# All low-half subtractions of the expert layers on GpSimd, with a new order of all instructions

## Chip, cores and metric

The kernel runs on the 8 cores of one Trainium2 chip. Each core takes 8 of the 64 graphs and all of the weights; no core waits for another. The metric is device time in microseconds (us) of the slowest core. TensorE is PE in the profile, VectorE is DVE, ScalarE is ACT, GpSimd is POOL, SyncE is SP.

## What is computed

x has the shape 64 x 128 x 128 (graphs, nodes, features), adj is 128 x 128. Eight sublayers follow each other, each as `x = x + f(layernorm(x))`:

```
x = x + _L0_gnn_ref(...)   # masked attention over the graph
x = x + _L0_ffn_ref(...)   # 8 experts, hidden 512, relu, top 2
x = x + _L1_gnn_ref(...)   # two graph convolutions, then LSTMs over windows of 1, 2, 3, 4 nodes
x = x + _L1_ffn_ref(...)   # 8 experts, hidden 128, gelu, top 2
x = x + _L2_gnn_ref(...)   # edge attention over 256 edges
x = x + _L2_ffn_ref(...)   # 16 experts, hidden 256, relu, top 2, layernorm
x = x + _L3_gnn_ref(...)   # three parts of adj, one weight each
x = x + _L3_ffn_ref(...)   # 8 experts, hidden 256, gelu, top 2
```

Every expert of an ffn is computed for every token and weighed with the token's router weight (zero for most).

## The kernel before

A core's 8 graphs are two groups, g0 and g1, of 4 graphs (512 tokens). For each group and layer there is a chain of small dependent stages (a Norm; the gnn: Attention, Convolutions with Lstm and AddHidden, Edges, or Hops; a second Norm; Routing), and then a Mixture, the ffn. A Mixture is here called M, layer, group: M0g1 is that of layer 0, group 1. M0 and M2 have 32 units (128 hidden features each), M1 8 and M3 16 for each group, 176 in all. The chain of a layer can only start when the Mixture of the layer before, of the same group, has ended (Tail adds its result to x); the other group is independent, so one group's chain can run beside the other group's Mixture.

A unit goes through these steps (the classes of the same names):

- Up (PE, lines 883 to 885): three matmuls 128x512; weights and activations are split in a high and a low fp32r half, and high x high, high x low and low x high are summed.
- Hid (ACT, L938): bias and relu or gelu, out of PSUM. Two PSUM banks serve Up, so Up of unit k waits for Hid of k-2.
- Spread (PE, L912), once for each expert, and Scale (DVE, L956): times the router weight.
- High (ACT, L972): the high half of the scaled activation, by a rounding copy.
- Low (L989): the low half, scaled minus high, 128x512, both inputs in SBUF. `POOLED` says which units of eight are done on GpSimd, the others on VectorE. Down waits for the one semaphore or the other (`wait_low`).
- Down (PE, L1032 to L1034; before unit 0 the output biases, L1025): three matmuls that add into the group's output bank. Five buffers serve the hidden activations, so Hid of unit k waits for Down of k-5. After the last Down, Tail copies the bank out on ACT (L1063).

Weights are split in halves too (Split: ACT L425, then DVE or POOL L434 in turn, for the LSTM weights DVE L436). An Lstm of window length p has p steps, one after the other: gates from the state (PE L1283, L1288), tanh (ACT L1356), cell (DVE L1374 to L1383), tanh (ACT L1360), new state (DVE L1394 to L1399). For a group these are 1 + 2 + 3 + 4 = 10 steps in series; AddHidden (L1419) follows.

Each engine executes its instructions in program order. That order comes from `merged` when the program is built: it keeps for each engine the time at which it is free by a table of costs, and at each turn takes the row (a chain, or a part of a Mixture) whose next stage has the smallest rank, which is its start plus `YIELD` of the row and of the stage's class. `DELAY` holds back the start of some rows. One list results, and each engine takes its own instructions out of it; a stage that comes late in the list blocks all that stands behind it on its engine.

Of the kernel before, what the change touches and what calls it, by code (L numbers as in the profile page):

```python
# [787 lines left out]
class Mixture:  # L788


    NS, UPS = 5, 2
    POOLED = (1, 3, 5, 7)

    def __init__(self, chip, routing, split, former):
        self.former, self.side = former, routing.side
# [24 lines left out]
    def lows(self, u, pooled):  # L820

        mine = [i for i in range(8) if (i in self.POOLED) == pooled]
        return u // 8 * len(mine) + sum(i < u % 8 for i in mine)

    def is_pooled(self, u):
        return u % 8 in self.POOLED

# [1065 lines left out]
def ticks_of(*stages):  # L1893
# [6 lines left out]

YIELD = {"chains": [[0.25, 0.6], [0.0, 0.0], [0.0, 0.0], [-0.5, -0.75]],
         "mixtures": [[0.0, 0.0], [-0.5, -0.5], [0.0, -0.25], [-0.1, 0.0]],
         "tables": 0.8, "biases": 1.25, "splits": [1.5, 0.5, 2.35, 2.6], "stages": {"Up": 0.0, "Down": 0.5, "Spread": 0.0, "Hid": 0.0, "Scale": 0.0, "High": 0.0, "Low": 0.0, "Norm": 0.0, "Routing": 0.0, "Attention": -0.1, "Lstm": 0.0, "Edges": 0.0, "Hops": 0.15, "Convolutions": 0.0, "Tail": 0.25, "AddHidden": 0.15}}
DELAY = {"layer_one": 17.0, "tables": 0, "split2": 33.0, "split3": 63.0, "second": 20.0}


class Row:
# [8 lines left out]
def merged(rows):  # L1918

    order, ended = [], {}
    free = {engine: 0.0 for engine in "PAVG"}
    rows = list(rows)
    while True:
        best = None
        rows = [row for row in rows if row.at < len(row.ticks)]
        for row in rows:
            stage, t = row.ticks[row.at]  # L1930
            needs = stage.needs(t)
            if row.at == 0:
                needs = needs + row.after
            if all(tick in ended for tick in needs):
                ready = max([row.clock] + [ended[tick] + (row.delay if row.at == 0 and tick in row.after else 0.0) for tick in needs])
                start = min([max(ready, free[engine]) for engine, _ in stage.costs(t) if engine.isupper()], default=ready)
                rank = start + row.yields + YIELD["stages"].get(type(stage).__name__, 0.0)
                if best is None or rank < best[0]:
                    best = rank, start, ready, row
        if best is None:  # L1940
            return order
        start, ready, row = best[1:]
        stage, t = row.ticks[row.at]
        order.append((stage, t))
        row.at += 1
        ends = [ready]
        for engine, cost in stage.costs(t):
            free[engine.upper()] = max(ready, free[engine.upper()]) + cost
            if engine.isupper():
                ends.append(free[engine])  # L1950
        ended[stage, t] = max(ends) + HOP
        row.clock = ended[stage, t] if stage.chained else start + row.gap


def program(nc, ins, out):
    with ExitStack() as keep:
# [21 lines left out]
        for layer in LAYERS:  # L1978
            for g, side in enumerate(chip.sides):
# [11 lines left out]
                else:  # L1991
# [6 lines left out]
                chains.append(Row([norm, *stages, routing_norm, routings[-1]], ends[g],  # L1998
                                  DELAY["second"] if layer.n == 0 and g else 0.0, yields=YIELD["chains"][layer.n][g]))
                parts += [Row([part], yields=YIELD["mixtures"][layer.n][g]) for part in [mixture.tail] + mixture.parts]  # L2000
                ends[g] = mixture.tail, mixture.tail.ticks - 1

        first, second = mixtures[0], mixtures[1]
        order = merged(chains + parts + [
            Row([setup], delay=3.0), Row([layer_one], delay=DELAY["layer_one"], yields=YIELD["biases"]),
            Row([tables], (setup, 0), DELAY["tables"], yields=YIELD["tables"]),
            Row([splits[0]], delay=10.0, gap=0.8, yields=YIELD["splits"][0]),
            Row(biases, delay=9.0, yields=YIELD["biases"]),
            Row([lstm_split, splits[1]], (first.up, 0), gap=1.5, yields=YIELD["splits"][1]),
            Row([hop_parts], (tables, tables.ticks - 1)),  # L2010
            Row([splits[2]], [(mixture.down, mixture.K - 1) for mixture in (first, second)], DELAY["split2"], gap=1.5, yields=YIELD["splits"][2]),
            Row([splits[3]], [(lstm, lstm.ticks - 1) for lstm in lstms], DELAY["split3"], gap=1.5, yields=YIELD["splits"][3])])
        with nc.Block() as block:
# [133 lines left out]
```

## Time and profile before

| what | us |
|---|---|
| median of 3 runs | 537.31 |
| lowest and highest | 536.88, 540.02 |
| the profiled execution, its own time | 537.83 |
| its span on the slowest core (core 3) | 536.3 |
| spans of all cores | 532.0 to 536.3 |

Busy shares of that span: PE 85%, DVE 68%, ACT 66%, POOL 35%. Matmuls are pipelined and their ends are modelled, so PE's busy time says where PE had work, not how much of its peak was used. The busy share is an average over very different stages, so it is read by stretches.

### The profile page before, as it was taken

Reading aid. Unit: us, or ns where it says so; the run is one execution under the profiler, and the core shown is the slowest. Engines: PE = TensorE matmul, PEld = TensorE weight load, DVE = VectorE, ACT = ScalarE, POOL = GpSimd, SP = SyncE. Lnnn points to the kernel's source line nnn. Section 1 sums busy time; section 2 is a strip of 40 time slices with the busy share of each in tenths; the row PEclk is TensorE's granted clock in tenths of the full one; section 3 lists DMA queues with packets and bytes.
Section 4 is the critical chain, followed back from the end, with each engine's and each line's share of the span. In section 5 each row is a group of like instructions: output and inputs, shape, how many; then the busy total and the mean of one; then the engine's idle time right before and its main releaser. Section 6 shows DMA issues by size and latency. Waiting matters only on the chain.

```text
span 536.3 us, 8741 instructions; the slowest of 8 cores (532.0 to 536.3 us)
## 1 busy us (share of the span) xinstructions
PE 453.7 (85%) x2049; PEld 338.3 (63%) x2049; DVE 365.4 (68%) x925; ACT 352.9 (66%) x680; POOL 186.3 (35%) x183
## 2 busy tenths in 40 slices
PE   2647999878899987987795789999999999969796
PEld 2435667655787866666684555787666676637463
DVE  2788997746878885564627568656678777875573
ACT  2467797745778756555542587776777768756674
POOL 4261484321332241122111205523345461544142
PEclk9967899969999996997768699999999999999798
DMA  8940000000000009100000400000000000000000
GB/s 235 309 156 2 1 2 1 1 1 2 0 2 2 0 2 258 56 1 1 1 2 27 130 1 1 2 1 1 1 2 1 2 0 2 1 1 0 2 20 21
DMA packets 2786, 16.74 MB, mean 31 GB/s; under 512 B 305, under 2 KB 305, under 8 KB 1074
## 3 DMA queue, kind: packets, MB, share of 16 engines
q1 hardware_dynamic: 2738, 16.18, 9.8%
q8 instruction: 20, 0.33, 0.3%
q14 instruction: 28, 0.23, 0.1%
HBM read 15.65 MB, written 0.52 MB: 30 GB/s over the span
## 4 chain that ended last, share of the span: by engine, by line
PE 60%; DVE 14%; issue 11%; ACT 10%; POOL 2%; DMA 1%; DVEq 1%; POOLq 0%; ACTq 0%; SPq 0%
PE group_psum L883 7%; PE group_psum L885 6%; PE group_psum L884 6%; PE group_psum L1032 5%; PE group_psum L1034 5%; PE group_psum L1033 5%; PE group_psum L912 3%; DVE group_work L956 3%; PE group_psum L519 3%; ACT group_work L938 2%; PE group_psum L1265 2%; PE group_psum L1283 2%; PE group_psum L670 2%; ACT group_hid_high L972 2%; DVE group_hid_low L989 1%
## 5 line engine op out<-in xcount | busy, mean ns | idle before, releaser
L989 POOL TENSOR_TENSOR group_hid_low<-group_work,group_hid_high 128x512 fp32r<-128x512 f32 x88 | 118.4, 1347 | 239.2 <-ACT group_hid_high L972 239.0
L938 ACT ACTIVATE group_work<-group_psum,constants 128x512 f32<-128x512 f32 x176 | 119.1, 686 | 49.4 <-PE group_psum L1034 28.2
L956 DVE TENSOR_TENSOR group_work<-group_work,group_psum 128x512 f32<-128x512 f32 x176 | 117.0, 682 | 38.7 <-PE group_psum L912 23.8
L972 ACT ACTIVATE group_hid_high<-group_work 128x512 fp32r<-128x512 f32 x176 | 108.0, 628 | 35.6 <-DVE group_work L956 35.0
L989 DVE TENSOR_TENSOR group_hid_low<-group_work,group_hid_high 128x512 fp32r<-128x512 f32 x88 | 69.7, 793 | 23.8 <-ACT group_hid_high L972 23.4
L883 PE MATMUL group_psum<-tokens_high,big_high 128*128 128x512 f32 x128 | 58.4, 456 | 3.8 <-ACT group_work L938 3.1
L1032 PE MATMUL group_psum<-group_hid_high,big_high 128*128 128x512 f32 x128 | 55.8, 436 | 3.0 <-DVE group_hid_low L989 2.0
L885 PE MATMUL group_psum<-tokens_high,big_low 128*128 128x512 f32 x128 | 52.3, 408 | 0.0
L884 PE MATMUL group_psum<-tokens_low,big_high 128*128 128x512 f32 x128 | 52.2, 408 | 0.0
L1033 PE MATMUL group_psum<-group_hid_low,big_high 128*128 128x512 f32 x128 | 51.0, 398 | 0.0
L1034 PE MATMUL group_psum<-group_hid_high,big_low 128*128 128x512 f32 x128 | 50.9, 398 | 0.0
L434 POOL TENSOR_TENSOR big_low<-big_raw,big_high 128x512 fp32r<-128x512 f32 x16 | 23.3, 1461 | 42.1 <-ACT big_high L425 42.1
L519 PE MATMUL group_psum<-constants,group_work 128*128 128x128 f32 x72 | 19.4, 353 | 19.3 <-ACT group_work L488 11.1
L883 PEld LDWEIGHTS group_psum<-tokens_high,big_high 128*128 128x128 f32 x128 | 25.3, 197 | 16.4 <-issue 12.1
L912 PE MATMUL group_psum<-own_weights,selector 128*128 128x512 bf16 x80 | 31.0, 389 | 4.5 <-DVE group_work L956 2.3
L488 ACT ACTIVATE group_work<-x_all,group_shift,group_rstd 128x128 f32<-128x128 f32 x64 | 26.4, 484 | 7.6 <-POOL group_shift L502 7.6
L1032 PEld LDWEIGHTS group_psum<-group_hid_high,big_high 128*128 128x128 f32 x128 | 24.6, 192 | 9.9 <-issue 5.5
L885 PEld LDWEIGHTS group_psum<-tokens_high,big_low 128*128 128x128 f32 x128 | 25.2, 197 | 6.2
L519 PEld LDWEIGHTS group_psum<-constants,group_work 128*128 128x128 f32 x72 | 11.2, 168 | 27.0 <-issue 26.3
L1034 PEld LDWEIGHTS group_psum<-group_hid_high,big_low 128*128 128x128 f32 x128 | 24.3, 190 | 5.8
L884 PEld LDWEIGHTS group_psum<-tokens_low,big_high 128*128 128x128 f32 x128 | 25.4, 199 | 4.0 <-issue 0.5
L1033 PEld LDWEIGHTS group_psum<-group_hid_low,big_high 128*128 128x128 f32 x128 | 24.5, 191 | 4.5
(273 smaller groups left out, 897.8 us busy)
## 6 DMA issues: line engine op xcount, KB each, us to landing
big_raw<-in_experts SPq DMA_DIRECT2D x8, 1024.0 KB, 13.5
mid_raw<-in_lstm SPq DMA_DIRECT2D x2, 1024.0 KB, 23.2
mid_raw<-in_experts SPq DMA_DIRECT2D x2, 1024.0 KB, 8.0
small_raw<-in_experts SPq DMA_DIRECT2D x1, 1024.0 KB, 26.4
constants<-in_constants SPq DMA_DIRECT2D x1, 972.5 KB, 8.2
x_all<-in_x SPq DMA_DIRECT2D x2, 256.0 KB, 11.1
out<-x_all SPq DMA_DIRECT2D x2, 256.0 KB, 2.2
constants<-in_constants SPq DMA_DIRECT2D x1, 487.5 KB, 5.3
```

Source lines behind the costliest of these rows:

```text
L519: mm = pe.transpose(tile_of(fill.psum, b), tile_of(source, b), chip.const("ident"))
L883: pe.matmul(bank, w.high[:, mix.first(k)], high_x, start=True, stop=False)
L884: pe.matmul(bank, w.high[:, mix.first(k)], low_x, start=False, stop=False)
L885: pe.matmul(bank, w.low[:, mix.first(k)], high_x, start=False, stop=True).then_inc(mix.up_ready, 1)
L912: pe.matmul(mix.side.spread[:, :], chip.selector[:, e:e + 1].to_broadcast([P, P]), chip.own_weights[mix.g][:, :], start=True, stop=True).t ...
L938: act.activation(mix.hidden(k), mix.side.up[k % mix.UPS][:, :], mix.layer.act, bias=self.chip.const(f"b1_{mix.layer.n}")[:, k:k + 1]).then ...
L956: dve.tensor_tensor(mix.hidden(k), mix.hidden(k), mix.side.spread[:, :], ALU.mult).then_inc(mix.scaled_ready, 1)
L972: act.activation(mix.halves(k)[0], mix.hidden(k), ACT.Copy).then_inc(mix.high_ready, 1)
L989: return engine.tensor_tensor(low, mix.hidden(k), high.bitcast(F32), ALU.subtract)
L1032: pe.matmul(bank, w.high[:, mix.second(k)], high, start=False, stop=False)
L1033: pe.matmul(bank, w.high[:, mix.second(k)], low, start=False, stop=False)
L1034: pe.matmul(bank, w.low[:, mix.second(k)], high, start=False, stop=(k == mix.K - 1)).then_inc(mix.down_ready, 1)
```

## The change

`POOLED` names all eight units of eight, so every Low is issued on GpSimd; 88 of the 176 were there before. The numbers in `YIELD` and `DELAY` are others, so all engines get another order. No operation is added or taken away.

```diff
-    POOLED = (1, 3, 5, 7)
+    POOLED = (0, 1, 2, 3, 4, 5, 6, 7)
...
-DELAY = {"layer_one": 17.0, "tables": 0, "split2": 33.0, "split3": 63.0, "second": 20.0}
+DELAY = {"layer_one": 12.0, "tables": 2, "split2": 8, "split3": 60.0, "second": 18.0}
```

GpSimd at the start of M0g0, in the kernel before (group0_hid_low1 is the low half in buffer 1 of 5 of g0; big_low and small_low are low halves of weights; L495 to L502 are a Norm's):

```order
L989 TENSOR_TENSOR group0_hid_low1<-group0_work1,group0_hid_high1 128x512
L989 TENSOR_TENSOR group0_hid_low3<-group0_work3,group0_hid_high3 128x512
L989 TENSOR_TENSOR group0_hid_low0<-group0_work0,group0_hid_high0 128x512
L989 TENSOR_TENSOR group0_hid_low2<-group0_work2,group0_hid_high2 128x512
L989 TENSOR_TENSOR group0_hid_low4<-group0_work4,group0_hid_high4 128x512
L434 TENSOR_TENSOR small_low<-small_raw,small_high 128x512
L495 TENSOR_TENSOR group1_var_eps<-group1_means,constants 128x4
L498 TENSOR_TENSOR group1_rstd<-group1_var_eps,constants 128x4
```

The same place of GpSimd now:

```order
L989 TENSOR_TENSOR group0_hid_low0<-group0_work0,group0_hid_high0 128x512
L989 TENSOR_TENSOR group0_hid_low1<-group0_work1,group0_hid_high1 128x512
L989 TENSOR_TENSOR group0_hid_low2<-group0_work2,group0_hid_high2 128x512
L989 TENSOR_TENSOR group0_hid_low3<-group0_work3,group0_hid_high3 128x512
L989 TENSOR_TENSOR group0_hid_low4<-group0_work4,group0_hid_high4 128x512
L989 TENSOR_TENSOR group0_hid_low0<-group0_work0,group0_hid_high0 128x512
L989 TENSOR_TENSOR group0_hid_low1<-group0_work1,group0_hid_high1 128x512
L989 TENSOR_TENSOR group0_hid_low2<-group0_work2,group0_hid_high2 128x512
L495 TENSOR_TENSOR group1_var_eps<-group1_means,constants 128x4
L498 TENSOR_TENSOR group1_rstd<-group1_var_eps,constants 128x4
```

Every unit's low half stands in GpSimd's queue, ahead of the Norm of the other group; the splits of the small weights have moved to a later place.

PE at the second step of the longest LSTM (p = 4) of g0, in the kernel before (group0_state are the LSTM's state halves; group1_hid and tokens_high1 belong to M0g1):

```order
L1283 MATMUL group0_psum<-group0_state_high,mid_high 128x128
L1283 MATMUL group0_psum<-group0_state_high,mid_low 128x128
L1288 MATMUL group0_psum<-group0_state_low,mid_high 128x128 x4
L1032 MATMUL group1_psum<-group1_hid_high2,big_high 128x512
L1033 MATMUL group1_psum<-group1_hid_low2,big_high 128x512
L1034 MATMUL group1_psum<-group1_hid_high2,big_low 128x512
L1032 MATMUL group1_psum<-group1_hid_high3,big_high 128x512
L1033 MATMUL group1_psum<-group1_hid_low3,big_high 128x512
L1034 MATMUL group1_psum<-group1_hid_high3,big_low 128x512
```

The same step of the same LSTM now:

```order
L1283 MATMUL group0_psum<-group0_state_high,mid_high 128x128
L1283 MATMUL group0_psum<-group0_state_high,mid_low 128x128
L1288 MATMUL group0_psum<-group0_state_low,mid_high 128x128 x4
L1258 MATMUL group1_psum<-lstm_selector,lstm_bias_rows 128x512 x4
L1265 MATMUL group1_psum<-group1_hid_high0,mid_high 128x256
L1265 MATMUL group1_psum<-group1_hid_high0,mid_low 128x256
```

Behind the step stands no longer M0g1 but the LSTM of g1 (p = 2). The two chains of layer 1 now run beside each other, and M0g1 lies ahead of them. The start of g0's first LSTM now:

```order
L1032 MATMUL group1_psum<-group1_hid_high3,big_high 128x512
L1033 MATMUL group1_psum<-group1_hid_low3,big_high 128x512
L1034 MATMUL group1_psum<-group1_hid_high3,big_low 128x512
L1032 MATMUL group1_psum<-group1_hid_high4,big_high 128x512
L1033 MATMUL group1_psum<-group1_hid_low4,big_high 128x512
L1034 MATMUL group1_psum<-group1_hid_high4,big_low 128x512
L1258 MATMUL group0_psum<-lstm_selector,lstm_bias_rows 128x512 x3
L1265 MATMUL group0_psum<-tokens_high0,mid_high 128x512
```

These are Down of units 28 and 29 of M0g1: 30 of its 32 units end before that LSTM begins; in the kernel before, none of them did. Edges of g0 stood beside the LSTM of g1 before and stands behind it now, beside M1g1; Edges of g1 stays beside M2g0.

## Rows read from the trace of the kernel before

**Rows 1.** Busy time by stretch, core 3: PE, PEld, DVE, ACT, POOL, then PEclk.

```profile
50.20:106.60 56.40, 52.02 (x212) 37.02 (x211) 48.08 (x80) 45.03 (x86) 29.09 (x23) 0.94 0.00 1
106.60:129.20 22.60, 16.13 (x68) 11.97 (x68) 10.49 (x53) 10.91 (x23) 2.82 (x6) 0.77 0.00 1
129.20:195.40 66.20, 63.52 (x331) 51.92 (x331) 55.38 (x104) 51.56 (x101) 19.62 (x15) 1.00 0.00 1
225.10:292.40 67.30, 54.45 (x278) 46.88 (x276) 35.70 (x92) 34.28 (x76) 13.36 (x12) 0.80 0.00 1
400.10:462.30 62.20, 59.66 (x266) 42.76 (x265) 50.17 (x115) 48.01 (x88) 30.26 (x27) 1.00 0.00 1
```

**Rows 2.** Groups of instructions by line, the five of a Mixture's unit off PE.

```profile
L938 ACT ACTIVATE group_work<-group_psum,constants 128x512 f32<-128x512 f32 x176 | 119.1, 686 | 49.4 <-PE group_psum L1034 28.2 <-PE group_psum L885 20.0
L989 POOL TENSOR_TENSOR group_hid_low<-group_work,group_hid_high 128x512 fp32r<-128x512 f32 x88 | 118.4, 1347 | 239.2 <-ACT group_hid_high L972 239.0
L956 DVE TENSOR_TENSOR group_work<-group_work,group_psum 128x512 f32<-128x512 f32 x176 | 117.0, 682 | 38.7 <-PE group_psum L912 23.8 <-ACT group_work L938 13.4 <-issue 0.4
L972 ACT ACTIVATE group_hid_high<-group_work 128x512 fp32r<-128x512 f32 x176 | 108.0, 628 | 35.6 <-DVE group_work L956 35.0 <-issue 0.2
L989 DVE TENSOR_TENSOR group_hid_low<-group_work,group_hid_high 128x512 fp32r<-128x512 f32 x88 | 69.7, 793 | 23.8 <-ACT group_hid_high L972 23.4
```

**Rows 3.** Timeline of PE, two matmuls of a Down at full clock: start, length.

```profile
443.52 0.39 PE L1034 MATMUL group_psum<-group_hid_high,big_low 128*128 128x512 f32 x1
443.76 0.39 PE L1032 MATMUL group_psum<-group_hid_high,big_high 128*128 128x512 f32 x1
```

**Rows 4.** Timeline of PE and ACT, marks at which stages begin or end.

```profile
50.16 0.82 PE L1025 MATMUL group_psum<-own_weights,b 48*128 48x512 bf16 x3
...
129.26 0.89 PE L1258 MATMUL group_psum<-lstm_selector,lstm_bias_rows 128*128 128x512 f32 x3
...
302.19 0.76 PE L883 MATMUL group_psum<-tokens_high,big_high 128*128 128x512 f32 x1
...
400.11 0.58 ACT L1063 ACTIVATE group_work<-group_psum 128x512 f32<-128x512 f32 x1
...
508.87 0.82 PE L1025 MATMUL group_psum<-own_weights,b 48*128 48x512 bf16 x3
...
531.43 0.60 ACT L1063 ACTIVATE group_work<-group_psum 128x512 f32<-128x512 f32 x1 [2.60 <-PE group_psum L1034]
```

**Rows 5.** Timeline of DVE, ends of the LSTMs (L1419) and starts of Norms (L472).

```profile
195.35 1.28 DVE L1419 TENSOR_TENSOR group_work<-tokens_high,tokens_low 128x512 f32<-128x512 f32 x1
...
291.61 0.87 DVE L472 BATCH_NORM_STATS2 group_stats<-x_all 128x6 f32<-128x128 f32 x4
292.39 0.68 DVE L1419 TENSOR_TENSOR group_work<-tokens_high,tokens_low 128x512 f32<-128x512 f32 x1
...
340.90 0.87 DVE L472 BATCH_NORM_STATS2 group_stats<-x_all 128x6 f32<-128x128 f32 x4
...
377.71 0.87 DVE L472 BATCH_NORM_STATS2 group_stats<-x_all 128x6 f32<-128x128 f32 x4
```

**Rows 6.** Timeline of ACT in the LSTM of g1: starts of windows 2, 3, 4 (L1345), two steps.

```profile
233.61 0.76 ACT L1345 ACTIVATE group_hid_high<-tokens_high 128x256 fp32r<-128x256 f32 x2 [0.57 <-DVE tokens_high L1394]
...
244.57 0.99 ACT L1345 ACTIVATE group_hid_high<-tokens_high 128x168 fp32r<-128x168 f32 x2 [0.60 <-DVE tokens_high L1394]
...
267.11 1.22 ACT L1345 ACTIVATE group_hid_high<-tokens_high 128x128 fp32r<-128x128 f32 x2 [0.65 <-DVE tokens_high L1394]
...
277.77 0.66 ACT L1356 ACTIVATE group_work<-group_psum 128x256 f32<-128x256 f32 x2 [3.30 <-PE group_psum L1288]
...
281.81 0.66 ACT L1356 ACTIVATE group_work<-group_psum 128x256 f32<-128x256 f32 x2 [1.49 <-PE group_psum L1288]
```

**Rows 7.** Timeline of POOL and DVE, two Lows that meet.

```profile
448.61 1.30 POOL L989 TENSOR_TENSOR group_hid_low<-group_work,group_hid_high 128x512 fp32r<-128x512 f32 x1 [2.47 <-ACT group_hid_high L972]
...
448.69 1.76 DVE L989 TENSOR_TENSOR group_hid_low<-group_work,group_hid_high 128x512 fp32r<-128x512 f32 x1
```

More of the change, by code:

```diff
@@ L1899 @@
 HOP = 0.35
-YIELD = {"chains": [[0.25, 0.6], [0.0, 0.0], [0.0, 0.0], [-0.5, -0.75]],
-         "mixtures": [[0.0, 0.0], [-0.5, -0.5], [0.0, -0.25], [-0.1, 0.0]],
-         "tables": 0.8, "biases": 1.25, "splits": [1.5, 0.5, 2.35, 2.6], "stages": {"Up": 0.0, "Down": 0.5, "Spread": 0.0, "Hid": 0.0, "Scale": 0.0, "High": 0.0, "Low": 0.0, "Norm": 0.0, "Routing": 0.0, "Attention": -0.1, "Lstm": 0.0, "Edges": 0.0, "Hops": 0.15, "Convolutions": 0.0, "Tail": 0.25, "AddHidden": 0.15}}
-DELAY = {"layer_one": 17.0, "tables": 0, "split2": 33.0, "split3": 63.0, "second": 20.0}
+YIELD = {"chains": [[0.25, 0.4], [-0.1, 0.0], [-0.15, -0.45], [-0.4, -0.5]],
+         "mixtures": [[0.25, -0.15], [-0.3, 0.5], [-0.4, -0.4], [0.05, -0.4]],
+         "tables": 1.1, "biases": 1.2, "splits": [1.05, 1.6, 1.15, 0.7], "stages": {"Up": 0.0, "Down": 0.1, "Spread": 0.0, "Hid": 0.25, "Scale": 0.0, "High": 0.5, "Low": 0.4, "Norm": -0.1, "Routing": 0.2, "Attention": -0.1, "Lstm": -0.1, "Edges": 0.1, "Hops": -0.8, "Convolutions": 0.25, "Tail": 0.05, "AddHidden": -0.25}}
+DELAY = {"layer_one": 12.0, "tables": 2, "split2": 8, "split3": 60.0, "second": 18.0}
 class Row:
```

## Prediction

> **What bounds the kernel now.** I read the busy time by stretch first, then the groups by line, then the timeline, from which I took the marks that cut the run. In the busy shares by stretch the reader is to see that no one engine bounds the run. From 50.2 to 106.6, where M0g0 runs beside the Attention of g1, PE is busy 52.0 of 56.4 us, DVE 48.1, ACT 45.0, POOL 29.1 [rows 1]: PE leads, and DVE follows closely. In the LSTM of g0 with M0g1 beside it (129.2 to 195.4) PE has work for 63.5 of 66.2 us. In the LSTM of g1 (225.1 to 292.4) there is no Mixture for most of the time: PE has work for 54.5 of 67.3 us at a mean granted clock of 0.80, where 1.00 is the level of 2.4 GHz and 0.50 that of 1.2, and DVE and ACT are half idle. That is a chain that waits for itself. So some stretches are bound by throughput, with PE first, and others by the length of a chain with too little beside it.
>
> For a unit, PE starts a matmul of 512 columns each 0.24 us or a little less (443.52 to 443.76) [rows 3], so six of them and the share of a Spread take about 1.45 us. On ACT a unit takes 0.69 + 0.63 = 1.31, on DVE 0.68 for Scale and half of 0.79 for its Lows, 1.08, and on POOL half of 1.35, 0.67 [rows 2]. After the change DVE has 0.68 and POOL 1.35. PE still leads, ACT and POOL stand close behind.
>
> **What moving the Lows costs.** 88 x 0.793 = 69.7 us leave DVE, and 88 x 1.347 = 118.5 come to POOL [rows 2], which goes from 35% of the span to 35% + 118.5 / 536.3 = 57%, some 305 us. As throughput this is covered: POOL needs 1.35 us for a unit and PE 1.45. As latency each moved Low is 1.35 - 0.79 = 0.55 us later. Inside a Mixture five buffers hide that: a unit goes through 0.69 + 0.68 + 0.63 + 1.35 + 0.7 us with Low on GpSimd, about 4.1 and some waits between engines, or near 1 us per unit with five in flight, less than PE's 1.45. It shows at most at the first unit of a Mixture, 8 x 0.55 = 4.4 us, less where the other group has work; the last unit of each was on GpSimd already. The gain is where DVE was nearly full, in M0g0. If the cover goes, that is if POOL queues two Lows, each costs 1.35 again. I take 0 for the move by itself, between +4 and -8 (DVE's 48.1 of 56.4 us brought down to where PE alone limits).
>
> **What the new order costs, stretch by stretch.** Before, the marks cut the span of 536.3 into: start to the first Down, 50.2; to the first LSTM of g0, 79.1 (129.3); to the end of both LSTMs, 163.1 (292.4); to the first Up of M2g0, 9.8 (302.2); to the end of M2g0, 97.9 (400.1); the rest, 136.2 [rows 4, 5]. The same marks after:
>
> (a) Start: the same chain, Norm, Attention, Norm, Routing of g0, stands at the head. 50.
>
> (b) To the first LSTM of g0: 62 units instead of 32, as 30 of M0g1 come ahead of it, and with them the Routing of g1 and the Convolutions of g0 as before. The first two stretches of before hold 52.0 and 16.1 us of PE work [rows 1]. The other 30 units go at the pace of a Mixture that has PE to itself, as M3g1 does: 16 units in 531.4 - 508.9 = 22.5 us, 1.41 each [rows 4], 42 us. The sum is 110. From below: 62 x 1.45 = 90 and at least 8 for the chains, 98. From above: 56.4 + 22.6 as before, and 30 units at M0g0's pace of 56.4 / 32 = 1.76, 132. I take 110, as DVE, the near second in M0g0, is out of the way.
>
> (c) Both LSTMs: in series stand the 10 steps of g0, and of g1 those which the order puts behind g0's last one, 3 of window 3 and 4 of window 4: 17 steps. Before, with other work between, g0 took 195.4 - 129.3 = 66.1 us for its 10, 6.6 each [rows 4, 5]. In g1's, a step lasted (244.6 - 233.6) / 2 = 5.5 in window 2, with the last of M1g0 beside it, and (267.1 - 244.6) / 3 = 7.5 in window 3, with Edges of g0 between; the shortest was 281.8 - 277.8 = 4.0 [rows 6]. Now the work between the steps of one group is the other group's steps, so the nearest row is 5.5; with a little for the input copies of each window, 5.7 x 17 = 97. From below: 4.0 x 17 and 3 us for each of four window starts, 80. From above: 66.1 and 7/10 of 67.3, 113. This is 66 less than the 163.1 of before.
>
> (d) To the first Up of M2g0: the price of the new order. Edges of g0 no longer lies beside the LSTM. AddHidden and the Tail of M1g0 take 5, a Norm, Edges and the way to the next Norm 377.7 - 340.9 = 36.8, and from there to the first Up 302.2 - 291.6 = 10.6 [rows 4, 5]: 52.4. M1g1 fits beside it (8 x 1.45 = 11.6). From below 47, with less beside it than those rows had; from above 66, with M1g1's units between. I take 52.5 instead of 9.8, a loss of 43.
>
> (e) M2g0 to its end: before, its second half waited for Edges and Routing of g1, which could start at 340.9 only, 38.7 after the first Up, when M1g1 was done. Now M1g1 is done before, so this Norm follows on the Routing of g0, about 12 us after the first Up. From that Norm to the end it took 400.1 - 340.9 = 59.2 [rows 4, 5]; a few more units fall into it, 4 us. 75, from 70 to 84.
>
> (f) The rest, 136.2 before: M2g1 with Tail, Hops and Routing of g0, then M3. DVE is busy 50.2 of 62.2 us in the first part [rows 1], so taking its Lows away helps the chains a little, and the later Lows take a little. 134, from 128 to 142.
>
> The sum is 50 + 110 + 97 + 52.5 + 75 + 134 = 518.5. The profiled execution took 537.8 for a span of 536.3, 1.5 more, and stands 0.5 above the median of the runs. That gives 520 us, 3.2% less than the median. Most of it is 66 saved in (c) and 23 in (e), paid with 31 in (b) and 43 in (d).
>
> **A rule that speaks against it.** Where two Lows meet, POOL starts at 448.61 and takes 1.30, DVE starts at 448.69 and takes 1.76 instead of some 0.69 [rows 7], so it ends 0.54 us after POOL's. The Trainium skill (SBUF — State Buffer, Who interferes with whom) says that a VectorE instruction with two SBUF inputs waits for a GpSimd instruction that reads SBUF, as they share a read interface; this trace agrees, at 1.07 us for this one. The Trainium skill (Perfetto Trace Analysis, Optimizing Scalar/DVE Operations) adds that moving work between those two engines might therefore not help. By this row the 88 DVE Lows that are gone take such waits with them; by that rule the other two-input instructions on DVE would pay instead, and the sum would be that of the third rival below.
>
> **Rivals.** First, throughput does not improve: ACT, and PE's waits for it, keep M0 at its pace of before. Then (b) is 132, and the sum 542. For it: ACT's 1.31 a unit is close to PE's 1.45. Against it: ACT was busy for only 45.0 of 56.4 us in M0g0 [rows 1]. Second, the cover is lost, and this makes it slower: with no Mixture beside them, the LSTMs run at the pace of g1's window 3, 7.5 us a step [rows 6], as PE then has gaps and its clock falls, as in that stretch (0.80). Then (c) is 17 x 7.5 = 128, 31 more than forecast: 551. It decides from 7.0 us a step on, where (c) passes 119 and the sum 542. Against it: window 3 of g1 had PE-heavy pieces of Edges between, and here the two LSTMs fill each other's waits. Third, the shared interface: routing has some eight small two-input instructions on DVE, 64 in all, and all stand in chains. If half of them meet a Low and wait 1.07 us, the sum grows by 34 to 554; it decides from 21 such waits on. For it: POOL's busy share rises from 35% to 57%. Against it: in that share the mean wait is shorter than the longest.
>
> **How the numbers follow.** A measurement of this kernel tells about 1% from no change, here 532 to 543. The forecast has a chance of 0.66, and its own range, from the bounds of (b) to (f) taken as independent, is 498 to 537; about 0.02 of it lies above 532. The first rival has 0.14, the second 0.12, the third 0.08. So faster has 0.64, the same 0.16, slower 0.20. The range, 498 to 549, leaves out the upper part of the second and third rivals and a little below.
>
> **What would show it.** In the changed profile: the first LSTM matmul (L1258) of g0 at 160, with DVE clearly under ACT ahead of it; the second AddHidden (L1419) near 257; the first Up of M2g0 near 310, its Tail near 385; POOL near 305 us busy in all. The prediction is wrong in (b) if that LSTM starts after 175, in (c) if a step takes over 7 us or the granted clock there lies far under 0.80, in the move of the Lows if PE's or DVE's waits for L989 on POOL grow from some us to tens.

## The result and the profile after

The change made the kernel slower: 551.17 us against 537.92 in the same session, ratio 1.024 (95% interval 1.020 to 1.028). Forecast was 520, from 498 to 549. The profiled execution has a span of 548.6 us on core 7. Some executions of most kernels here ran longer, with one die at a lower granted clock; every kernel time below is that of the others, of which e7 and e9 have two each.

Busy time of the whole run, from the page of the changed kernel:

```profile
PE 465.8 (85%) x2049; PEld 347.5 (63%) x2049; DVE 329.7 (60%) x837; ACT 356.7 (65%) x682; POOL 291.4 (53%) x271
```

POOL is near the 305 of the prediction. DVE should have lost the 69.7 us of its Lows and come from 365.4 to 295.7; it has 329.7. Its other instructions got 34 us longer.

The groups by line that answer to [rows 2]:

```profile
L989 POOL TENSOR_TENSOR group_hid_low<-group_work,group_hid_high 128x512 fp32r<-128x512 f32 x176 | 227.5, 1314 | 137.2 <-ACT group_hid_high L972 135.9
L956 DVE TENSOR_TENSOR group_work<-group_work,group_psum 128x512 f32<-128x512 f32 x176 | 116.9, 683 | 99.0 <-PE group_psum L912 71.2
L1032 PE MATMUL group_psum<-group_hid_high,big_high 128*128 128x512 f32 x128 | 55.9, 437 | 2.0 <-POOL group_hid_low L989 1.9
```

Scale (L956), one of whose inputs lies in PSUM, is as long as before, 0.68. PE hardly waits for GpSimd's Lows, 1.9 us for the two large layers and 4.7 in all. Who looks only at the waits that end in L989 finds nothing here.

The marks that answer to [rows 4, 5], in order of time (PE, DVE and ACT):

```profile
57.93 1.46 PE L1025 MATMUL group_psum<-own_weights,b 48*128 48x512 bf16 x3
...
170.00 0.89 PE L1258 MATMUL group_psum<-lstm_selector,lstm_bias_rows 128*128 128x512 f32 x3 [0.24 <-DVE tokens_low L1183]
...
228.84 0.69 DVE L1419 TENSOR_TENSOR group_work<-tokens_high,tokens_low 128x512 f32<-128x512 f32 x1
...
277.92 0.69 DVE L1419 TENSOR_TENSOR group_work<-tokens_high,tokens_low 128x512 f32<-128x512 f32 x1
...
332.14 0.76 PE L883 MATMUL group_psum<-tokens_high,big_high 128*128 128x512 f32 x1 [0.69 <-DVE group_logits L709]
...
415.60 0.60 ACT L1063 ACTIVATE group_work<-group_psum 128x512 f32<-128x512 f32 x1
```

Cut at these marks, the terms came out as (a) 57.9, (b) 112.1, (c) 107.9, (d) 54.2, (e) 83.5, (f) 133.0. Against the forecast (50, 110, 97, 52.5, 75, 134) three are off by more than 3 us: (a) by 7.9, (c) by 10.9, (e) by 8.5. The stretches that answer to [rows 1], from M0g0 to M2g1 (columns as there):

```profile
57.90:124.70 66.80, 60.79 (x251) 43.93 (x251) 49.27 (x104) 49.62 (x99) 44.79 (x40) 0.93 0.00 1
124.70:170.00 45.30, 45.06 (x205) 34.53 (x203) 28.55 (x46) 38.73 (x70) 40.69 (x34) 1.00 0.00 1
170.00:228.80 58.80, 46.03 (x256) 39.04 (x256) 36.93 (x85) 37.69 (x86) 12.91 (x11) 0.91 0.23 72
228.80:277.90 49.10, 41.44 (x178) 31.97 (x177) 29.73 (x92) 26.59 (x58) 15.78 (x14) 0.76 0.00 1
332.10:415.60 83.50, 78.33 (x358) 58.24 (x358) 45.85 (x121) 58.67 (x104) 49.82 (x44) 0.95 0.00 1
415.60:476.30 60.70, 57.83 (x261) 42.09 (x261) 40.38 (x97) 45.38 (x83) 47.95 (x43) 1.00 0.01 1
```

In the second row M0g1 runs at PE's pace, as forecast. In the two LSTM rows PE is neither full nor all the time at the clock's upper level. In M2g0, PE alone has 78.3 us of work where 75 was forecast for the whole stretch.

### The profile page after: what moved, and what is told of

Same layout as the page of the kernel before. It is cut to its first block, busy times and chain, and to the rows that moved or that the text cites. A ratio compares the mean times of both kernels' runs of the same rounds, so it can differ in the third digit from the quotient of the medians.

```text
span 548.6 us, 8743 instructions; the slowest of 8 cores (543.5 to 548.6 us)
## 1 busy us (share of the span) xinstructions
PE 465.8 (85%) x2049; PEld 347.5 (63%) x2049; DVE 329.7 (60%) x837; ACT 356.7 (65%) x682; POOL 291.4 (53%) x271
## 4 chain that ended last, share of the span: by engine, by line
PE 59%; DVE 17%; issue 10%; ACT 8%; DMA 2%; POOL 2%; DVEq 1%; POOLq 0%; SPq 0%; ACTq 0%
PE group_psum L883 7%; PE group_psum L885 6%; PE group_psum L884 6%; PE group_psum L1032 6%; PE group_psum L1033 5%; PE group_psum L1034 5%; PE group_psum L912 3%; DVE group_work L956 3%; DMA big_raw<-in_experts 2%; PE group_psum L519 2%; PE group_psum L1265 1%; PE group_psum L670 1%; ACT group_work L938 1%; PE group_psum L1025 1%; PE group_psum L1838 1%
## 5 line engine op out<-in xcount | busy, mean ns | idle before, releaser
L989 POOL TENSOR_TENSOR group_hid_low<-group_work,group_hid_high 128x512 fp32r<-128x512 f32 x176 | 227.5, 1314 | 137.2 <-ACT group_hid_high L972 135.9
L956 DVE TENSOR_TENSOR group_work<-group_work,group_psum 128x512 f32<-128x512 f32 x176 | 116.9, 683 | 99.0 <-PE group_psum L912 71.2
L972 ACT ACTIVATE group_hid_high<-group_work 128x512 fp32r<-128x512 f32 x176 | 106.8, 627 | 26.8 <-DVE group_work L956 26.5
L885 PE MATMUL group_psum<-tokens_high,big_low 128*128 128x512 f32 x128 | 52.5, 410 | 0.0
L884 PE MATMUL group_psum<-tokens_low,big_high 128*128 128x512 f32 x128 | 52.5, 410 | 0.0
L434 POOL TENSOR_TENSOR big_low<-big_raw,big_high 128x512 fp32r<-128x512 f32 x16 | 20.9, 1313 | 48.0 <-ACT big_high L425 48.0
L495 POOL TENSOR_TENSOR group_var_eps<-group_means,constants 128x4 f32<-128x4 f32 x16 | 3.5, 222 | 48.3 <-DVE group_means L477 48.3
L912 PEld LDWEIGHTS group_psum<-own_weights,selector 128*128 128x128 bf16 x80 | 8.2, 102 | 31.6 <-issue 31.5
L519 PE MATMUL group_psum<-constants,group_work 128*128 128x128 f32 x72 | 17.8, 347 | 7.6 <-ACT group_work L488 3.1
## 6 DMA issues: line engine op xcount, KB each, us to landing
big_raw<-in_experts SPq DMA_DIRECT2D x8, 1024.0 KB, 13.6
```

The costliest lines, as they stand in the source:

```text
L519: mm = pe.transpose(tile_of(fill.psum, b), tile_of(source, b), chip.const("ident"))
L884: pe.matmul(bank, w.high[:, mix.first(k)], low_x, start=False, stop=False)
L885: pe.matmul(bank, w.low[:, mix.first(k)], high_x, start=False, stop=True).then_inc(mix.up_ready, 1)
L912: pe.matmul(mix.side.spread[:, :], chip.selector[:, e:e + 1].to_broadcast([P, P]), chip.own_weights[mix.g][:, :], start=True, stop=True).t ...
L956: dve.tensor_tensor(mix.hidden(k), mix.hidden(k), mix.side.spread[:, :], ALU.mult).then_inc(mix.scaled_ready, 1)
L972: act.activation(mix.halves(k)[0], mix.hidden(k), ACT.Copy).then_inc(mix.high_ready, 1)
```

## The experiments

Line numbers of a run can differ by a few from those of the kernel before, where its edit added lines. The first theory after the result was that the order costs the 13 us, by the three terms that missed, and the Lows nothing.

**e1 and e2: one half of the change each.** Both keep a kernel's list of all stages line for line and change only who executes the even Lows; the planner's price of a Low is held by a set of its own.

```diff
...
-        return [("G", 1.25) if self.mix.is_pooled(self.mix.units + k) else ("V", 0.6)]
+        return [("G", 1.25) if (self.mix.units + k) % 8 in PLANNED else ("V", 0.6)]
# e1: numbers of before, PLANNED = (1, 3, 5, 7), POOLED = all eight
# e2: changed numbers, PLANNED = all eight, POOLED = (1, 3, 5, 7)
```

> The order of all instructions is that of the kernel before, line for line (the planner still prices every second Low as VectorE's); only the engine that executes the even Lows changes, all 176 run on GpSimd. Theory of the order: the move by itself costs nothing, 537 us, between 530 and 542 (the prediction's -8 to +4), and the 13 us of the change come from the order alone. Rival, the Lows: they queue on GpSimd and hold up VectorE through the shared read interface, and most of the 13 us come with them: 546 to 552 us. By the theory the waits of the Down matmuls (L1032) for GpSimd's Lows stay below 10 us in all, by the rival they are 15 us or more, or the waits of PE for VectorE grow by as much.

> The order of all instructions is that of the changed kernel, line for line, but every second Low stays on VectorE as before. Theory of the order: 548 to 555 us, as slow as the changed kernel within 1%. Rival, the Lows: 537 to 545 us, near the kernel before. If the move and the order need each other, this kernel is slower than both, over 556 us.

e1 took 550.22 us, ratio 1.026 (1.021 to 1.031). e2 took 558.27, 1.038 (1.036 to 1.040). Both halves make the kernel slower, the move by 12.6 in the old order, and in the new order the move saves 7. The theory fell: in the old order the Lows by themselves cost as much as the whole change. PE's waits for Lows there went from 6.0 us (3.2 for GpSimd's, 2.8 for VectorE's) to 13.6, between the 10 of the theory and the 15 of the rival.

**e3 and e4: the start alone.** The list is put together from two plans: up to the first Down the one order, behind it the rest in the other.

```diff
...
+        old, new = plan(OLD), plan(NEW)
+        head = old[:old.index((mixtures[0].down, 0))]
+        order = head + [tick for tick in new if tick not in head]
# e3 as shown, all Lows on GpSimd; e4 with old and new exchanged, Lows as before
```

> The changed kernel, with all Lows on GpSimd, but up to the first Down every instruction stands in the order of the kernel before; behind it the rest follows in the changed order. Theory: the start is what the changed order makes 8 us later (first Down's bias matmul, L1025, at 57.9 instead of 50.2), since splits, tables and bias casts stand ahead of the Attention's steps on VectorE, and all of it reaches the end: 543 us, 541 to 546, with L1025 at 50 to 52. Rival, the lateness is taken up behind the start, as the stretch up to the LSTM is bound by PE's work and not by when Down begins: 549 to 552 us with the same early L1025.

> The other way round: the kernel before, with every second Low on VectorE, but up to the first Down every instruction stands in the changed order. Theory: 545 us, 542 to 548, with the first Down's bias matmul (L1025) at 56 to 59 although no Low has moved. Rival, the lateness is taken up later: 537 to 540 us. Second rival, the late start comes from GpSimd's first Lows: L1025 stays at 50 to 52 here.

e4 took 543.94, ratio 1.012 (1.010 to 1.014): the new start alone costs 6.3 us, and L1025 stands at 59.4 though no Low has moved. e3 took 552.22, no better than the changed kernel. Its first Up stands at 43.3 instead of 46.7, but its L1025 at 55.7, not at the 50 to 52 that both its theory and its rival took for granted, and the first LSTM began at 171.4: the seam of the two plans brought waits. So the late start costs the old order 6 us; that it costs the new one as much is not shown.

**e5, e6, e7, e9: what a Low on GpSimd does to others.** All four keep the old order and the odd Lows on GpSimd. In the 88 even units Down multiplies the high half twice, so PE's work is the same and nobody needs the low half. Nobody does these Lows in e5; GpSimd does them in e6; in e7 and e9 GpSimd writes zeros instead.

```diff
# all four, PE: wait for High only, and in Down of an even unit
...
+        if not mix.is_pooled(mix.units + k):
+            low = high
# e6, GpSimd (Hid of unit k + 5 waits for it)
...
+            self.low_half(pool, k).then_inc(self.mix.low_ready[0], 1)
# e7: eight pieces of 64 columns; e9: fourteen of 36, in the same place
...
+            for n in range(8):
+                last = pool.memset(self.mix.hidden(k)[:, n * P // 2:(n + 1) * P // 2], 0.0)
```

> The order of the kernel before; the 88 Lows that stood on VectorE are left out altogether, on either engine, and the Down of these units multiplies the high half twice, so TensorE's work is the same. It is the move of the Lows at no cost at all. Theory of this stage (the 12.6 us of the move alone come from what GpSimd's Lows do to others): 530 to 537 us. If it is not below 537, the 69.7 us that leave VectorE were never on the path and the move had nothing to win in this order.

> As the run before, but GpSimd executes the 88 Lows, at their places in the order, and nobody waits for their result (Down multiplies the high half twice; only the tile's next writer waits, five units later). Theory A, what costs is GpSimd's hold on the read interface and its queue: 545 to 551 us, nearly the 550 of the kernel with only the move. Theory B, what costs is that Down waits longer for a Low that takes 1.3 instead of 0.7 us: 532 to 539 us.

> As the run before, but in the place of each of the 88 Lows GpSimd writes zeros in eight pieces of 64 columns: about as long a time on GpSimd's queue (estimate 1.2 us, from 0.205 us for 128 columns at line 263), but it reads nothing from SBUF. Theory A1, the shared read interface costs: within 3 us of the run that leaves the Lows out, and VectorE's small instructions as short as before (L1396 at 0.42, L436 at 0.55). Theory A2, the queue costs, as the odd Lows stand behind these: within 3 us of the run whose Lows aren't waited for. Between them, both do.

> As the run with memsets, where a group of eight held GpSimd for 0.75 us only (66.3 us for 88 groups) instead of a Low's 1.3; now fourteen pieces of 36 columns each, an estimated 1.2 us. If the shared read interface alone makes GpSimd's Lows dear, still 531 to 535 us, within 3 us of the run that leaves the Lows out. If the queue has a part that the short memsets did not show, 538 us or more.

e5: 531.10 us, ratio 0.987 (0.985 to 0.989). e6: 549.35, 1.023 (1.020 to 1.027). e7: 532.1 and 533.0 in two runs, without an interval. e9: ratio 0.990 (0.982 to 0.998), about 533. So a move at no price would have won 6.5 us; GpSimd's Lows cost 18.3 even when nobody waits for them; e1, where Down waits for them, is 0.9 slower still, less than the intervals tell apart; and GpSimd's queue, held with writes for 0.75 us a unit (e7) or 0.95 (e9), costs 1 or 2.

A Low holds the queue for 1.3, and that these runs do not price. The odd Lows, which Down still needs, stand behind the even ones. PE's waits for them, two of the three groups, in e5 and then in e6:

```profile
L1033 PE MATMUL group_psum<-group_hid_high,big_high 128*128 128x512 f32 x128 | 55.3, 432 | 2.6 <-POOL group_hid_low L991 1.7 <-ACT group_hid_high L974 0.9
L1033 PE MATMUL group_psum<-group_hid_high,mid_high 128*128 128x512 f32 x32 | 14.8, 461 | 2.3 <-POOL group_hid_low L991 1.9 <-DVE group_work L958 0.3
...
L1037 PE MATMUL group_psum<-group_hid_high,big_high 128*128 128x512 f32 x128 | 55.6, 434 | 6.4 <-POOL group_hid_low L993 5.3 <-ACT group_hid_high L976 0.9
L1037 PE MATMUL group_psum<-group_hid_high,mid_high 128*128 128x512 f32 x32 | 14.5, 453 | 3.0 <-POOL group_hid_low L993 2.9
```

With the third group they are 3.9 us in e5, 4.8 in e7 and 10.3 in e6, where 9.7 end in Lows that GpSimd began as soon as it was through with the instruction before. So up to some 6 of the 18.3 may be the queue. The rest, an estimated 12 or more, is left to what GpSimd's reading does to VectorE. Groups of DVE in e5 and then in e6 (x20 is L1396 of the kernel before, x12 its L1378). First e5:

```profile
L1399 DVE SCALAR_TENSOR_TENSOR group_work<-group_work 128x128 f32<-128x128 f32 (+3 forms) x20 | 9.4, 470 | 0.0
L436 DVE SCALAR_TENSOR_TENSOR mid_low<-mid_raw,mid_high 128x128 fp32r<-128x128 f32 (+1 forms) x16 | 7.9, 539 | 0.3 <-ACT mid_high L425 0.2
L1381 DVE SCALAR_TENSOR_TENSOR group_work<-group_work 128x128 f32<-128x128 f32 (+2 forms) x12 | 4.0, 336 | 9.0 <-ACT group_work L1359 8.9
```

The same groups in e6, and Scale:

```profile
L1403 DVE SCALAR_TENSOR_TENSOR group_work<-group_work 128x128 f32<-128x128 f32 (+3 forms) x20 | 11.6, 579 | 0.0
L436 DVE SCALAR_TENSOR_TENSOR mid_low<-mid_raw,mid_high 128x128 fp32r<-128x128 f32 (+1 forms) x16 | 11.5, 764 | 0.2 <-ACT mid_high L425 0.2
L1385 DVE SCALAR_TENSOR_TENSOR group_work<-group_work 128x128 f32<-128x128 f32 (+2 forms) x12 | 6.5, 543 | 8.7 <-ACT group_work L1363 8.6
L960 DVE TENSOR_TENSOR group_work<-group_work,group_psum 128x512 f32<-128x512 f32 x176 | 117.2, 684 | 95.2 <-PE group_psum L914 55.3 <-ACT group_work L942 38.8
```

The same instructions in the same order got longer, while Scale (the last row) did not. All of DVE went from 300.4 to 320.0 us busy, 19.6 more, and the kernel 18.3 slower. That the two sums are close does not show that each such wait lies in a chain: up to the AddHidden of g0, VectorE's instructions got 14 us longer and the kernel lost 9; in M2 they got 5 longer and it lost 8. With memsets (e7) VectorE is busy for 301.5 in all, and line 436 takes about as long as in e5:

```profile
L436 DVE SCALAR_TENSOR_TENSOR mid_low<-mid_raw,mid_high 128x128 fp32r<-128x128 f32 (+1 forms) x16 | 8.0, 546 | 0.2 <-ACT mid_high L425 0.2
```

One step of the LSTM of g0 in e6, with M0g1 beside it, shows how. POOL there, by its timeline:

```profile
151.65 1.30 POOL L993 TENSOR_TENSOR group_hid_low<-group_work,group_hid_high 128x512 fp32r<-128x512 f32 x1 [1.75 <-ACT group_hid_high L976]
153.14 1.58 POOL L993 TENSOR_TENSOR group_hid_low<-group_work,group_hid_high 128x512 fp32r<-128x512 f32 x1 [0.19 <-ACT group_hid_high L976]
```

DVE in the same 3 us:

```profile
152.09 1.14 DVE L1385 SCALAR_TENSOR_TENSOR group_work<-group_work 128x256 f32<-128x256 f32 x1 [0.72 <-ACT group_work L1363]
153.15 0.41 DVE L1387 SCALAR_TENSOR_TENSOR group_work<-group_work 128x256 f32<-128x256 f32 x1
153.66 1.33 DVE L1390 SCALAR_TENSOR_TENSOR group_work<-group_work 128x256 f32<-128x256 f32 x1
```

Three instructions of the cell, with both inputs in SBUF and 256 columns each. The first and the third start while a Low runs, take 1.14 and 1.33, and end 0.3 us behind it (153.23 against 152.95, 154.99 against 154.72). The middle one starts together with a Low and takes 0.41; there the Low takes 1.58 instead of 1.30. This is the rule of the Trainium skill (SBUF — State Buffer, Who interferes with whom) that the prediction weighed; there it also says that a GpSimd instruction which only writes SBUF does not contend with such a VectorE instruction, and e7 agrees (301.5 us of VectorE against 300.4).

An instruction with one input paid too. One of the casts of Routing, 0.17 in e5, starts 0.27 behind a Low in e6, which lasts until 460.25, and ends 0.03 after it:

```profile
459.23 1.05 DVE L750 CAST group_top_atf<-group_top_at 128x8 f32<-128x8 uint32 x1
```

**e8: the LSTM of g1 with nothing between its steps.**

```diff
...
+        moved = [mixture.routing.norm, mixture.routing, mixture.tail] + mixture.parts
...
+        order = [tick for tick in order[:end] if tick[0] not in moved] + [tick for tick in order[:end] if tick[0] in moved] + order[end:]
# mixture is M1g0, end is behind the AddHidden of g1
```

> The changed kernel, with everything of M1g0 and of the Norm and Routing ahead of it moved from between the last seven LSTM steps of g1 to behind their AddHidden. Theory: these steps took 7.0 instead of 5.7 us because M1g0's pieces stand between them on all four engines; with nothing between, the stretch between the two AddHidden falls from 49.1 to 40 or less (5.7 a step), and the whole kernel gets slower all the same, 555 to 565 us, since M1g0 then stands bare. Rival, the lost cover (the clock falls when little runs beside the LSTM): the stretch stays at 49 or grows toward 52 (7.5 a step), with a granted clock below the 0.76 of before.

The kernel took 571.75 us, ratio 1.064 (1.060 to 1.067), more than expected, as M1g0 now stands bare. The stretch between the two AddHidden:

```profile
228.80:263.50 34.70, 22.45 (x104) 20.60 (x102) 16.82 (x43) 12.16 (x31) 3.85 (x3) 0.66 0.00 0
```

34.7 us instead of 49.1, 5.0 for each of seven steps instead of 7.0, although the granted clock fell from 0.76 to 0.66. The pieces of M1g0, its Norm and its Routing between the steps made them long; the lost cover, with its falling clock, did not.

**e10 and e11: the opposite of the change.** The old order, line for line, with a quarter of the Lows on GpSimd, and with none.

```diff
-    POOLED = (1, 3, 5, 7)
+    POOLED = (3, 7)
...
# e11: POOLED = ()
```

> The opposite of the change: the order of the kernel before, line for line, with every fourth Low on GpSimd (44) and 132 on VectorE. By the runs so far a Low on GpSimd costs the kernel (550.2 - 531.1) / 88 = 0.22 us and one on VectorE (537.6 - 531.1) / 88 = 0.07. Theory, these prices hold the other way too: 44 x 0.15 = 6.5 us faster than before, 531 us, 529 to 534. Rival, VectorE gets full beside M0g0 (48.1 of 56.4 us were busy) and M0g1: 538 to 546 us.

> As the run before, with all 176 Lows on VectorE and none on GpSimd. Theory, the prices hold: 13 us faster than before, 525 us. Rival, VectorE is full in the stretches of layer 0 and PE waits for its Lows there: 540 us or more, with the waits of L1032 for L989 on VectorE over 15 us.

537.76 and 537.36 us, ratios 0.998 (0.995 to 1.000) and 0.997 (0.994 to 0.999): no gain to speak of, and no loss. The prices do not hold the other way. By the same marks, e11 has 91.9 instead of 97.0 us between the two AddHidden, and 63.5 instead of 62.2 for M2g1 and 48.9 instead of 46.7 for M3g0: won beside an LSTM, lost beside a Mixture. Neither kernel is a version worth having.

**e12: less work for PE in layer 2.** In M2 the product of the high weights with the low half is left out of Down.

```diff
+        if mix.layer.n != 2:
             pe.matmul(bank, w.high[:, mix.second(k)], low, start=False, stop=False)
```

> The changed kernel; in layer 2 the Down of a unit leaves out the product with the low half of the activations, so that TensorE has 2 x 32 matmuls of 0.24 us, some 7.5 us for each group, less to do, and every other wait stays. Theory: M2g0 (from its first Up to its Tail) took 83.5 instead of the forecast 75 because TensorE's work alone is 78: the stretch falls by 6 to 8, to 76 or 77, and the one to the Tail of M2g1 (60.7, 57.8 busy) by 5 to 7. Rival, the chain Edges, Norm, Routing of g1 sets it: 82 or more.

540.61 us, 10.6 less than the changed kernel. The stretches of M2g0 (from its first Up) and of M2g1:

```profile
333.10:410.70 77.60, 70.83 (x326) 50.49 (x326) 46.24 (x120) 58.19 (x104) 50.58 (x44) 0.97 0.00 1
410.70:468.40 57.70, 52.23 (x229) 35.70 (x229) 40.64 (x97) 44.57 (x82) 46.96 (x42) 1.00 0.00 1
```

M2g0 fell by 5.9 (from 83.5), just short of the 6 to 8 of the theory, M2g1 only by 3.0 of 5 to 7. PE's work sets most of (e), not all of it; what else holds M2g1 is not shown.

**e13, e16, e17: the prices in the new order.** The same edits as in e5, e9 and e6, on the changed order.

> The order of the changed kernel, line for line, with the odd Lows on GpSimd; the 88 even ones are left out on both engines and Down multiplies the high half twice, as in the run that did this in the order of before (531.1 us). It prices the Lows in the new order: 558.3 us with the even ones on VectorE, 551.2 with all on GpSimd. Theory 1, beside a Mixture that runs alone GpSimd's Lows disturb nobody, as VectorE's work there is Scale, which stays at 0.68 us: 547 to 551, so that the moved Lows cost at most 4 us here against 19 in the old order, and the new order is 16 to 20 us slower than the old one by itself. Theory 2, they cost about the same 19 us in either order: 530 to 535, and the new order by itself costs nothing; its slowness is then all due to the Lows, wherever they stand.

> The changed order, line for line; for each of the 88 even Lows GpSimd writes fourteen pieces of zeros (0.95 us a group by 83.2 us for 88 groups in the old order), reads nothing from SBUF, and nobody waits for them; Down multiplies the high half twice. With the even Lows left out the new order measured 537 with cores whose spans lay between 527 and 540. If the order by itself is slow: 536 to 541. If it is as fast as the old one (531): 529 to 535.

> The changed order, line for line; GpSimd executes the 88 even Lows, nobody waits for their result, and Down multiplies the high half twice. If in the new order too the price of GpSimd's Lows is the read interface: 547 to 551 us, within 4 of the changed kernel. If it is Down's wait for the later result, since the new order puts the Lows in bursts: 537 to 543.

e13 has a ratio of 0.999 (0.995 to 1.003), some 537, which rules out its first theory (547 to 551); but the spans of its cores lie from 526.8 to 540.2, too wide for the second, and e16 was run for that. It took 532.40, ratio 0.991 (0.988 to 0.994), and e17 545.34, 1.014 (1.011 to 1.017). By itself the new order is therefore as fast as the old one, as far as these runs tell: 532.4 against some 533 with the same memsets. So GpSimd's Lows disturb others in this order too. Neither end of e17's expectation was met: the Lows that nobody waits for cost 12.9 more than the memsets here, and Down's wait for them another 5 or 6 (551.2 and 545.3 are from different sessions). The queue is hardly a rival in this order: PE's waits for the odd Lows are 1.0 us in e16 and 1.9 in e17. VectorE is busy for 308.2 and 329.0; so of the 34 us by which its other instructions got longer, 12.5 came with the new order and the odd Lows, and 20.8 with the even Lows on GpSimd.

| the 88 even Lows | old order | new order |
|---|---|---|
| nobody's, memsets on GpSimd | 533 (e9) | 532.4 (e16) |
| on GpSimd, not waited for | 549.4 (e6) | 545.3 (e17) |
| on GpSimd | 550.2 (e1) | 551.2 (the changed kernel) |
| on VectorE | 537.6 (the kernel before) | 558.3 (e2) |

Why e2 was so slow its trace tells in part. Its order is planned for Lows that cost VectorE nothing; put back there, PE waits for VectorE's Lows for 12.7 us, 2.8 in the kernel before (PE of e2, two of the three groups):

```profile
L1035 PE MATMUL group_psum<-group_hid_high,big_high 128*128 128x512 f32 x128 | 57.0, 446 | 7.3 <-DVE group_hid_low L992 7.1 <-POOL group_hid_low L992 0.3
L1035 PE MATMUL group_psum<-group_hid_high,mid_high 128*128 128x512 f32 x32 | 14.0, 437 | 3.4 <-DVE group_hid_low L992 3.1 <-POOL group_hid_low L992 0.3
```

**e14 and e15: other degrees of stacking.** All Lows on GpSimd; e14 plans with the numbers of before and the changed ones for the chains and Mixtures of layers 0 and 1, e15 with the changed numbers and, under "stages", those of before. The lines of e14 that differ from before:

```diff
...
+"chains": [[0.25, 0.4], [-0.1, 0.0], [0.0, 0.0], [-0.5, -0.75]],
+"mixtures": [[0.25, -0.15], [-0.3, 0.5], [0.0, -0.25], [-0.1, 0.0]],
```

> All Lows on GpSimd, planned with the numbers of before, but with the changed ones for the chains and Mixtures of layers 0 and 1. In the order that comes out only 4 of M0g1's 32 units stand ahead of the LSTM of g0 (none before, 30 in the changed kernel); the rest runs beside it. If the stacking, M0g1 ahead of the LSTMs, is what costs, and the move of the Lows another 12 to 19 us where M0g1 stands beside the LSTM: 546 to 553 us, like the run with the move alone. If a plan made for GpSimd's price avoids what the Lows cost: 532 to 540.

> All Lows on GpSimd, planned with the changed numbers but the kinds' numbers (Up, Down, Norm and so on) of before: 17 of M0g1's 32 units stand ahead of the LSTM of g0 and 15 beside it. If what the stacking saves on the Lows it pays in cover, as the two kernels with none and with 30 ahead are within 1 us of each other, this one lies there too: 547 to 555. If there is a best point between them: under 545. If the plan matters more than the number ahead: over 556.

593.54 and 591.78 us, both 1.10 times the kernel before, far outside every expectation. They say nothing on stacking: the plans came apart later. The last Tails of e14 (ACT; M2g0, M2g1, M3g0, M3g1):

```profile
413.00 0.60 ACT L1063 ACTIVATE group_work<-group_psum 128x512 f32<-128x512 f32 x1 [3.51 <-PE group_psum L1034]
515.11 0.60 ACT L1063 ACTIVATE group_work<-group_psum 128x512 f32<-128x512 f32 x1 [1.45 <-PE group_psum L1034]
532.13 0.60 ACT L1063 ACTIVATE group_work<-group_psum 128x512 f32<-128x512 f32 x1 [0.56 <-PE group_psum L1034]
587.47 0.60 ACT L1063 ACTIVATE group_work<-group_psum 128x512 f32<-128x512 f32 x1 [3.15 <-PE group_psum L1034]
```

M2g1 ends 102 us behind M2g0 and M3g1 55 behind M3g0, where the changed kernel has 61 and 21. A plan's numbers belong together.

## Why the prediction was wrong

Between the forecast of 518.5 for the span and the 548.6 measured lie two errors, which e16 parts: its span, in the new order with nothing read by GpSimd for the even Lows, is 531.8. Neither alone would have made the kernel slower: e16 is 1% faster than the kernel before, and 16.8 for the Lows (below) on top of the forecast of 520 would be an estimated 537. The terms of e16, cut at the same marks, are 57.2, 108.6, 104.2, 55.1, 79.5 and 127.2.

- **The move, taken at 0.** This step failed: with the order as it came out, the kernel is 1% faster than before when GpSimd writes zeros for the even units (e16) and 2.4% slower when it does their Lows. The move as such is worth 6.5 us in the old order (e5), inside the bound of -8, and in the changed kernel PE's waits for the Lows stayed small, as forecast. But the larger part of the price is not a wait for the Low. It is a wait of VectorE's other instructions beside it: 13 us in the new order, some 12 to 18 in the old one, where the queue has a share. The prediction had the rule, the row [rows 7] and the sum (the third rival, 554), and gave it 0.08. Its argument against it, that the mean wait is shorter than the longest, bears on the size and not on whether it happens. It also counted Routing's instructions alone; those of the LSTM and of the splits pay most (L1396, L1378 and L436 in e6). That rival's 554 lies near the measured 551 by luck: it adds 34 us for the Lows to an order as forecast, where the Lows added 16.8 and the order's terms the rest. That waits for L989 grow to tens was named as the sign that the step is wrong, and it was the wrong sign, as they did not (4.7 us of PE's): the place to look is the length of VectorE's instructions.
- **(a), taken as unchanged.** 57.2 in e16, 7 late. The chain at its head is the same, but splits, tables and bias casts stand ahead of it in the in-order queues; 4.9 of the 7.8 in the changed kernel stand already at the first Up (46.7 instead of 41.8). e4 shows 6.3 us for this start in the old order.
- **(b), 110.** 108.6 in e16 and 112.1 in the changed kernel: right, and so is PE as the bound.
- **(c), 97.** 104.2 in e16, 107.9 after. The mechanism is right (17 steps in series); the term of 5.7 a step was mis-sized. The ten of g0 took 5.9, the seven of g1 7.0 (6.5 in e16), with M1g0 between them, and 5.0 without it (e8). The second rival decides from 7.0 on by a falling clock; the steps came close to it for another reason.
- **(d), 52.5.** 55.1 and 54.2: right.
- **(e), 75.** 79.5 and 83.5. The Norm came 14.3 behind the first Up instead of 12, and from it to the end the path took 65.2 in e16 and 69.2 after, where 59.2 and 4 were forecast. The 59.2 is from a stretch of before that began with 12 of the 32 Ups and 6 of the Downs of M2g0 done; here it begins with 7 and 1. PE's 76.5 us of work in e16 (78.3 after) set (e), for the most part (e12).
- **(f), 134.** 127.2 in e16: the new order is 7 us better here than forecast, and GpSimd's Lows take 5.8 of it back (133.0).

The sum: the terms of the order were 13.3 too small together (531.8 - 518.5), though e16 has in it what VectorE wins when its Lows are gone, so that the order's own gain of 17 came to nothing; and the Lows add 16.8 in the traces (548.6 - 531.8). Against the kernel before, order counts for nothing that the runs tell, and the Lows for some 14: 18.8 on GpSimd (551.2 - 532.4) in place of 4.6 on VectorE (537.6 - 533), both counted from the runs with memsets.

The range has an error of its own. Taken as independent (the root of the sum of their squares), the bounds of (b) to (f) reach 23 below 520 and 33 above, 497 to 553, and not to 537; some 537 comes out only if the upper bounds of (b) and (c) are left to the rivals. By the prediction's own bounds 551 was not far out.

What stays open is why e10 and e11 win nothing, how much of the late start the new order itself pays, and how much of the price in the old order is GpSimd's queue.

## What to carry to other kernels

Before work goes from VectorE to GpSimd, list the VectorE instructions that will run beside it and read SBUF, those with two inputs there first, and ask which stand in chains; most of the price was there, not at the consumer of the moved work. To price it, leave the work out, then let GpSimd do it with nobody waiting, then let it write only: three runs part the gain, the read interface and the queue, the last only as far as the writes hold GpSimd as long as the work did (0.95 of 1.3 us here). A stretch whose chain is stacked with other work lasts at least as long as PE's work in it, so add up that work before the length of a chain is carried over from another place; and test an order and a placement apart, since an order planned for one placement can be the worst for the other (558 us in e2).

## What was not expected of the hardware

- GpSimd's 88 additional Lows of 1.32 us made VectorE's other instructions 19.6 us longer in all (e6 against e5), and the kernel 18.3 slower. Instructions of 0.41 us took 1.14 and 1.33, and a cast with a single input 1.05 instead of 0.17.
- Seven LSTM steps became shorter, 5.0 instead of 7.0 us, at a lower granted clock (0.66 instead of 0.76).
